# Running the mixture's shared tiles before and after its experts, with placement and combination beside them

## The diff under test

The three blocks become one. Shared tiles 0 to 11 run beside the placement, then the 72 expert tiles, then shared tiles 12 to 31 beside the combination of all 32. In that last part, step i computes shared tile 12 + i, then combines the shared tile before it straight from its buffer and, for i below 12, also tile i, whose `base` was stored earlier. The scatter and both gathers take their indices straight from the tables, without copies, and the scatters no longer wait on earlier ones. The normalization's last pass moves from VectorE to ScalarE, with a product on GpSimd and a small operation on VectorE added. Loops over shared and combined tiles are unrolled. The combination's buffers lie over the experts' gate and up weights. Expert tiles' computation is unchanged.

```diff
+COVER = 12
...
+    steps = []
+    for i in range(TT - COVER):
+        made = [(COVER + i - 1, False)] if i else []
+        if i < COVER:
+            made.append((i, True))
+        steps.append(made)
+    steps.append([(TT - 1, False)])
+    order = [what for step in steps for what in step]
+    assert sorted(t for t, _ in order) == list(range(TT))
+    return steps, {t: q for q, (t, _) in enumerate(order)}
...
+        y_g = gu_sb[:, 0:4, 0:2, :]
+        acc = gu_sb[:, 0:4, 2, :]
+        res = gu_sb[:, 0:4, 3, :]
+        b_t = gu_sb[:, 4:8, 0, :]
...
+            for t in range(COVER):
+                store_base(t)
+                load_tile(t + 4)
+                if t == COVER - 3:
+                    sp.wait_ge(scattered, 16 * 2 * TT)
+                    sp.dma_start(who_all[:], table.rearrange("(p n) a -> p (n a)", p=P)).then_inc(who_in, 16)
...
+            for i in range(2):
+                sp.wait_ge(base_out[i], 16 * (COVER // 2))
+            for t in range(4):
+                load_base(t)
+            for i in range(TT - COVER):
+                t = COVER + i
+                if i:
+                    for done, _ in COMBINE_STEPS[i - 1]:
+                        store(done)
+                    if t + 3 < TT:
+                        sp.wait_ge(base_done, t)
+                        load_tile(t + 3)
+                if i + 4 < COVER:
+                    sp.wait_ge(first_added, COMBINE_AT[i] + 1)
+                    load_base(i + 4)
+            for step in COMBINE_STEPS[TT - COVER - 1:]:
+                for done, _ in step:
+                    store(done)
...
             pool.wait_ge(placed, 1)
             pool.wait_ge(zeroed, 16)
-            def scatter(j, first):
-                for s in range(4):
-                    if not first:
-                        for v in range(2):
-                            pool.wait_ge(scattered[2 * s + v], 16 * j)
-                        pool.sem_inc(passed, 1)
-                    nc.gpsimd.tensor_copy(who[:, s:s + 1], token[:, bass.ds(4 * j + s, 1)]).then_inc(copied, 1)
-                    for v in range(2):
-                        nc.gpsimd.tensor_copy(index[:, 2 * s + v:2 * s + v + 1],
-                                              col_i[4][:, v, bass.ds(4 * j + s, 1)]).then_inc(copied, 1)
-                    pool.wait_ge(copied, 12 * j + 3 * s + 3)
+            pool.sem_inc(passed, 1)
+            for t in range(TT):
+                for v in range(2):
+                    nc.gpsimd.indirect_dma_start(
+                        table, bass.IndirectOffsetOnAxis(ap=col_i[4][:, v, t:t + 1].bitcast(U32), axis=0),
+                        token[:, t:t + 1], None).then_inc(scattered, 16)
+
+            pool.wait_ge(who_in, 16)
+            pool.sem_inc(passed, 1)
+            for t in range(NT):
+                if t >= 4:
+                    pool.wait_ge(et_ready, t - 3)
                     pool.sem_inc(passed, 1)
-                    for v in range(2):
-                        nc.gpsimd.indirect_dma_start(
-                            table, bass.IndirectOffsetOnAxis(ap=index[:, 2 * s + v:2 * s + v + 1].bitcast(U32), axis=0),
-                            who[:, s:s + 1], None).then_inc(scattered[2 * s + v], 16)
-
-            scatter(0, True)
-            with pool.Fori(1, TT // 4) as j:
-                scatter(j, False)
-            for i in range(8):
-                pool.wait_ge(scattered[i], 16 * (TT // 4))
+                nc.gpsimd.indirect_dma_start(
+                    x_g[:, t % 4, :], None, x2, bass.IndirectOffsetOnAxis(ap=who_all[:, t:t + 1].bitcast(U32), axis=0),
+                ).then_inc(xg_in[t % 4], 16)
+
+            order = sorted(COMBINE_AT, key=COMBINE_AT.get)
+
+            def gather(q):
+                for k in range(2):
+                    nc.gpsimd.indirect_dma_start(
+                        y_g[:, q % 4, k, :], None, y,
+                        bass.IndirectOffsetOnAxis(ap=pos[:, k, order[q]:order[q] + 1].bitcast(U32), axis=0),
+                    ).then_inc(y_in[q % 4], 16)
+
+            for s in range(4):
+                pool.wait_ge(y_out[s], EXPERT_SLOTS)
+            pool.sem_inc(passed, 1)
+            for q in range(4):
+                gather(q)
+            for q in range(TT):
+                s = q % 4
+                pool.wait_ge(var_made, q + 1)
+                nc.gpsimd.tensor_tensor(rstd[:, s, :], var_eps[:, s, :], minus_half[:], ALU.pow).then_inc(rstd_made, 1)
+                pool.wait_ge(rstd_made, 2 * q + 1)
+                nc.gpsimd.tensor_tensor(shift_by[:, s, :], minus_mean[:, s, :], rstd[:, s, :], ALU.mult).then_inc(rstd_made, 1)
+                if q + 4 < TT:
+                    gather(q + 4)
 
         @block.tensor
...
+            for t in range(COVER):
+                step(t, t == 0, t == COVER - 1)
...
+            expert_turn(0, 0)
+            down(COVER - 1)
+            pe.wait_ge(gu_in, 16 * 2 * E)
+            pe.wait_ge(expert_known, 1)
+            expert_pipeline(pe, expert_step)
+            turn(COVER)
+            expert_down(NT - 1, 3, expert_of(NT - 1))
+
+            for t in range(COVER, TT):
+                up(t)
+                if t < TT - 1:
+                    turn(t + 1)
+                if t > COVER:
+                    down(t - 1)
+                turn_hidden(t)
+            down(TT - 1)
...
+            def norm(t):
+                q = COMBINE_AT[t]
+                s = q % 4
+                act.wait_ge(rstd_made, 2 * q + 2)
+                nc.scalar.activation(res[:, s, :], res[:, s, :], ACT.Identity, bias=shift_by[:, s, :],
+                                     scale=rstd[:, s, :]).then_inc(normal, 1)
...
+            for i in range(TT - COVER):
+                t = COVER + i
+                gate(t)
+                if t < TT - 1:
+                    x_high(t + 1)
+                h_high(t)
+                if i:
+                    for made_tile, _ in COMBINE_STEPS[i - 1]:
+                        norm(made_tile)
+            for step in COMBINE_STEPS[TT - COVER - 1:]:
+                for made_tile, _ in step:
+                    norm(made_tile)
...
+            def finish(t):
+                dve.wait_ge(d_ready, t + 1)
+                if t < COVER and t >= 2:
+                    dve.wait_ge(base_out[t % 2], 16 * (t // 2))
+                if t >= COVER + 2:
+                    dve.wait_ge(first_added, COMBINE_AT[t - 2] + 1)
+                nc.vector.scalar_tensor_tensor(out=out_t[:, t % 2, :], in0=ps_d[:, t % 2, :], scalar=sgate_all[:, t:t + 1],
+                                               in1=x_t[:, t % 4, :], op0=ALU.mult, op1=ALU.add).then_inc(base_done, 1)
...
+            def combine(t, stored):
+                q = COMBINE_AT[t]
+                s = q % 4
+                dve.wait_ge(y_in[s], 32 * (q // 4 + 1))
+                if stored:
+                    dve.wait_ge(b_in[t % 4], 16 * (t // 4 + 1))
+                else:
+                    dve.wait_ge(base_done, t + 1)
+                nc.vector.scalar_tensor_tensor(out=acc[:, s, :], in0=y_g[:, s, 0, :], scalar=weights[:, 0, t:t + 1],
+                                               in1=b_t[:, t % 4, :] if stored else out_t[:, t % 2, :],
+                                               op0=ALU.mult, op1=ALU.add).then_inc(first_added, 1)
+                dve.wait_ge(first_added, q + 1)
+                if q >= 4:
+                    dve.wait_ge(out_done[s], 16 * (q // 4))
+                nc.vector.scalar_tensor_tensor(out=res[:, s, :], in0=y_g[:, s, 1, :], scalar=weights[:, 1, t:t + 1],
+                                               in1=acc[:, s, :], op0=ALU.mult, op1=ALU.add).then_inc(added, 1)
+                dve.wait_ge(added, q + 1)
+                nc.vector.bn_stats(stats[:, s, :], res[:, s, :]).then_inc(stats_made, 1)
+                dve.wait_ge(stats_made, q + 1)
+                nc.vector.bn_aggr(mv[:, s, :], stats[:, s, :]).then_inc(aggr_made, 1)
+                dve.wait_ge(aggr_made, q + 1)
+                nc.vector.tensor_scalar(minus_mean[:, s, :], mv[:, s, 0:1], -1.0, None, ALU.mult)
+                nc.vector.tensor_scalar(var_eps[:, s, :], mv[:, s, 1:2], EPS, None, ALU.add).then_inc(var_made, 1)
...
+            x_low(0)
+            first_choice()
+            for t in range(COVER):
+                hidden(t)
+                if t < COVER - 1:
+                    x_low(t + 1)
+                if t:
+                    finish(t - 1)
+                h_low(t)
+                if t == 0:
                     second_choice()
...
+                elif t == 1:
+                    running = count()
+                elif t == 2:
+                    positions(running)
+            finish(COVER - 1)
...
+            expert_pipeline(dve, expert_step)
+            x_low(COVER)
+            expert_y_copy(NT - 1, 3)
+
+            for i in range(TT - COVER):
+                t = COVER + i
+                hidden(t)
+                if t < TT - 1:
```

(299 more changed lines are left out.)

461 lines of the change are left out of this document (84 added, 377 removed).

## The program it belongs to

```python
x = _layernorm(x + attn(x))                      # x2, 4096 tokens of 512
scores = xf @ gate_w.T
ew, ei = jax.lax.top_k(scores, 2);  ew = softmax(ew)
x1 = silu(einsum('td,ehd->teh', xf, w_gate))     # expert hidden size 256
x3 = einsum('td,ehd->teh', xf, w_up)
expert_out = einsum('teh,edh->ted', x1 * x3, w_down)
routed = sum of the two chosen expert_out, weighted by ew
shared = silu(xf @ sh_gate.T) * (xf @ sh_up.T) @ sh_down.T     # hidden size 512
sgate = sigmoid(xf @ se_gate_w.T)
x = _layernorm(x + routed + sgate * shared)
```

## The kernel as it stood

| | |
|---|---|
| median of 3 runs | 2503.62 us (2502.05 to 2507.49) |
| the profiled execution | 2501.52 us, span 2499.3 us |
| busy: TensorE / VectorE / ScalarE / GpSimd | 2229.5 / 1147.2 / 826.9 / 503.3 us |
| mean granted clock of TensorE | 0.952 |

### Profiler output for the unedited kernel

One profiled execution on the slowest core, in us unless ns is written; L12 is line 12 of the kernel. 1 busy time (PEld: TensorE's weight loads), 2 busy tenths in 40 slices (PEclk: granted clock), 3 DMA queues, 4 the chain that ended last, 5 costly groups with the idle time before them and its releaser, 6 DMA issues. The chain is left out here.

```text
span 2499.3 us, 36604 instructions
## 1 busy us (share of the span) xinstructions
PE 2229.5 (89%) x10548; PEld 1209.4 (48%) x10549; DVE 1147.2 (46%) x2105; ACT 826.9 (33%) x1476; POOL 503.3 (20%) x742
## 2 busy tenths in 40 slices
PE   7999999999999999999999996899997999999200
PEld 5544545444445444445444333678884444444000
DVE  6655554555554555654555404543331222222466
ACT  2355452455452455552455543211111111111000
POOL 1001102102202102202000005056002121121465
PEclk9999999999999999999999998999998999999655
DMA  4222223022123023123022015611112222222465
GB/s 143 60 65 57 64 61 106 27 65 68 52 61 111 23 65 81 45 63 107 19 63 60 14 37 192 270 59 59 56 51 71 93 89 87 92 85 83 156 210 188
DMA packets 105074, 209.93 MB, mean 84 GB/s; under 512 B 30560, under 2 KB 31072, under 8 KB 103264
## 3 DMA queue, kind: packets, MB, share of 16 engines
q1 hardware_dynamic: 92000, 172.39, 23.1%
q0 software_dynamic: 12928, 35.70, 5.0%
HBM read 112.78 MB, written 44.37 MB: 63 GB/s over the span
## 5 line engine op out<-in xcount | busy, mean ns | idle before, releaser
L702 DVE TENSOR_REDUCE max_half<-ps_side 128x1 f32<-128x512 f32 x1024 | 660.9, 684 | 496.5 <-PE ps_side L488 488.9
L620 ACT ACTIVATE probs<-ps_s 128x512 f32<-128x512 f32 x1024 | 569.6, 596 | 545.0 <-PE ps_s L505 521.6
L505 PE MATMUL ps_s<-q_stack,k_stack 97*128 97x512 f32 x1024 | 461.5, 454 | 28.9 <-ACT probs L620 23.9
L488 PE MATMUL ps_side<-k_stack,q_stack 96*128 96x512 f32 x1024 | 399.6, 401 | 4.8 <-DVE res L744 2.6
L505 PEld LDWEIGHTS ps_s<-q_stack,k_stack 97*128 97x128 f32 x1024 | 192.3, 189 | 363.4 <-issue 211.5
L519 PE MATMUL ps_ctx<-probs,v_sb 128*32 128x512 f32 x2048 | 275.2, 610 | 0.0
L519 PE MATMUL ps_sum<-probs,ones 128*32 128x512 f32 x2048 | 266.6, 592 | 0.0
L1548 PE MATMUL pe_h<-gu_sb,xT_e 128*128 x576 | 264.3, 602 | 1.3 <-ACT xT_e L1595 0.8
L405 POOL TENSOR_TENSOR ctx_sb<-ctx_sb,res 128x512 f32<-128x512 f32 x32 | 41.1, 1285 | 945.1 <-DMA res<-inv_rows 945.1
L488 PEld LDWEIGHTS ps_side<-k_stack,q_stack 96*128 96x128 f32 x1024 | 195.5, 191 | 38.7 <-issue 6.7
L1548 PEld LDWEIGHTS pe_h<-gu_sb,xT_e 128*128 128x128 f32 x576 | 104.8, 192 | 110.3 <-issue 110.2
(11 more groups left out here) (190 smaller groups left out, 2382.8 us busy)
## 6 DMA issues: line engine op xcount, KB each, us to landing
y_slots<-y_t SPq DMA_DIRECT2D x72, 256.0 KB, 2.6
k_stack<-kq_hi SPq DMA_DIRECT2D x128, 128.0 KB, 2.4
q_stack<-kq_hi SPq DMA_DIRECT2D x128, 128.0 KB, 2.5
k_stack<-kq_lo SPq DMA_DIRECT2D x64, 128.0 KB, 2.4
q_stack<-kq_lo SPq DMA_DIRECT2D x64, 128.0 KB, 2.5
res<-inv_rows SPq DMA_DIRECT2D x128, 64.0 KB, 2.0
probs<-x SPq DMA_DIRECT2D x16, 512.0 KB, 5.0
x<-res SPq DMA_DIRECT2D x32, 256.0 KB, 2.0
```

The costliest lines, as they stand in the source:

```text
L488: nc.tensor.matmul(bank, q_stack[par][0:3 * HD, h, t * P:(t + 1) * P], k_stack[par][0:3 * HD, h, half * HALF:(half + 1) * HALF], start=Tru ...
L505: nc.tensor.matmul(ps_s[:, (loc * HG + h) % RING, :], k_stack[par][0:3 * HD + 1, h, kt * P:(kt + 1) * P], q_stack[par][0:3 * HD + 1, h, ha ...
L620: nc.scalar.activation(probs[:, loc % 2, h, :], ps_s[:, (loc * HG + h) % RING, :], ACT.Exp, scale=HD ** -0.5).then_inc(probs_ready, 1)
L702: nc.vector.reduce_max(max_half[:, u // 2, u % 2:u % 2 + 1], bank, AX.X).then_inc(side_free, 1)
```

## Timing with the edit

New time over old: 0.9364, so faster.

The changed kernel takes 2345.16 us (median of 4 runs, 2343.47 to 2345.71) beside 2503.61 us before: a ratio of 0.9364, 95% interval 0.9348 to 0.938, 158 us less.

What follows compares the result with a forecast made beforehand. TensorE sets the time until 2325.9 us, then GpSimd bounds the 173 us combination. Sum: 2503.6 - 173 + 10 (tail) + 8 (stalls) + 3 (handover) - 8 (gap) = 2344, shaded to 2340 us, range 2322 to 2358.

Steps and rivals of the forecast that it cites:

- The main cause: End of kernel: the GpSimd-bound combination, 173 us after TensorE's last expert product, goes under 20 shared tiles; saving 173 us.
- Stalls in the doubled steps: Twelve last-part steps combining two tiles: GpSimd needs 2 x 4 to 5 us against TensorE's 9.2; 8 us lost.
- The forecast's last shading: Whole-kernel sum lowered from 2344 to 2340 us, since buffer rings of four may absorb most GpSimd excess.
- the rings: In the combination under shared tiles, rings of four may absorb most of GpSimd's excess; sum lowered to 2340 us.
- The gap ahead of the experts: Between first shared tiles and experts: TensorE's idle time partly stays, scatters end 1690 to 1720 us; saving 0 to 17, taken 8.
- Tail and second handover: After the last product, about 10 us stay exposed; where experts hand over to the later shared tiles, 3 us are lost.
- The other side: Last part: fixed engine orders add combination to shared tile, 160 us back; scatters idle TensorE 20 us more; 2520 us; slower 0.02.

## Review

### Why the prediction was right, and where its terms were off

The forecast was 2340 us (2322 to 2358); 2345.16 us were measured. The main cause is the one it named: the combination of 32 tiles, bound by GpSimd and its gathers, ran for 173 us after TensorE's last product, and now runs under 20 shared tiles that TensorE computes anyway. 10.3 us stay visible. Shown by its undoing: with everything else of the change kept and only the combination put behind the shared tiles, the kernel took 2460.9 us, 116 us more.

**How much is overlap, how much is a cheaper combination.** The prediction did not part these. The kernel before with nothing but direct indices in its combination (its GpSimd loop unrolled for that) took 2454.3 us, 49 us less. The changed kernel without its overlap took about the same, 2460.9 us. So in the open the combination costs 5.0 us a tile with index copies, 3.3 us without them, and 3.6 us in the changed form, which has one GpSimd product more. Hidden, that difference nearly vanishes: with the index copies and their waits put back ahead of the combination's gathers the changed kernel took 2351.4 us, 6 us more (11 us more in the overlapped part of the profiled execution, which came to it 3.5 us earlier). With the index copies kept in the combination the change still brings 152 us; the two gains do not add. What the normalization's move to ScalarE is worth under cover was not run.

**Stalls in the doubled steps: 8 us allowed, none measured.** This term was mis-sized. It charged each combined tile 4 to 5 us of GpSimd, as if most of the 0.8 us idle ahead of each gather would stay. The trace has 0.98 us per gather, 0.24 us ahead, and 0.96 us for root and product: 3.4 us, 6.8 us of a 9.1 us step for two tiles. TensorE was busy 109.20 of 109.20 us over twelve steps. For VectorE 8.2 us a step with two tiles were forecast; it was busy 7.4 us a step over these twelve, which hold 23 combinations (eleven steps have two, not twelve). With the copies back, two tiles take 10.1 us of GpSimd's time, more than a step has, and then the stalls appear: TensorE idles up to 2.7 us in 20 us. It waits for VectorE's product for the shared tile, VectorE for ScalarE's gate, and ScalarE, 73.7 us in all, for GpSimd. The forecast's last shading, from 2344 to 2340 us because the rings would absorb GpSimd's excess, had nothing to absorb.

**The gap ahead of the experts: a saving of 8 us taken, under 1 us measured.** This step failed, though within its own bounds of 0 to 17 us. The 17 us were too much from the start: TensorE was idle 40 - 27.4 = 12.6 us between 1860 and 1900 us, and its last shared product ended at 1886.1 us, not near 1883. Scatters without copies from a tile earlier were expected to end between 1690 and 1720 us, and they ended at 1708.5 us. But the twelve tiles ran out at 1702.7 us, and the table's load and the first gather come after the last scatter. TensorE idled 13.1 us where it had idled 10.3 us before. The change had also put the last shared tile's twelve down products, 3.0 us before, behind that wait, and there they took 4.9 us: the granted clock was 0.50 at the end of the idle time (the lower level, 1.2 GHz) and 0.55 in the 6 us after it, and the first product took 0.78 us instead of 0.39. From the end of that tile's last transpose to the experts' first down product it took 29.0 us before and 28.2 us now. With two more tiles ahead of the experts the wait was gone: 2329.0 us, 16 us less. So it is the wait for the placement, and no fixed price of the handover. Moving the twelve products ahead of the wait was not run.

**Tail and second handover.** 10 us were expected after the last product and 10.3 us measured; 3 us were allowed between experts and shared tiles, and about 1.5 us of TensorE idle time measured there.

**Luck in the number.** The 8 us of stalls that did not come and the 7 us of the gap that were not saved cancel almost fully. That the sum of the terms, 2344 us, came within 2 us of the 2345.16 us measured is owed to this, and says nothing for either term.

**The other side.** That the fixed orders of the engines would make combination and shared tile add up (2520 us) did not happen. VectorE's order has the shared tile's operands ahead of the combinations in each step, and the gathers run four tiles ahead: the trace has no wait of VectorE for a gathered row in that part, where the kernel with the copies put back has 4.7 us of it.

### What to carry to other kernels

When a phase without matmuls trails the kernel, look for matmul work that does not need to come before it, hold it back, and interleave it; the check is each helper engine's sum per step against TensorE's step (here 6.8 us for GpSimd and 7.4 us for VectorE against 9.1 us), while a serial chain behind the last product stays as the tail. Small gains inside the hidden phase are then worth only what they buy in slack: 49 us in the open were 6 us under cover. Choose how much work to put in front of a dependent phase from the end of its whole chain (last scatter, table load, first gather), not from the end of its longest part, and see that no work that is ready stands behind the wait in an engine's order.

### What the runs showed of the hardware

- A 0.19 us copy of 128 indices and a wait on it ahead of an indirect DMA cost about 0.75 us: 0.8 us idle with them, 0.24 to 0.26 us without. Two of them a tile come to about the 1.5 us a tile by which the time fell (49 us over 32 tiles).
- GpSimd's row of a gather ends long before its data are there: for 128 rows of 2 KB of x2, 0.94 us busy and 3.3 us (median) from issue to landing. The Trainium skill's page "Perfetto Trace Analysis", section "DMA Instruction — SWDGE (GPSIMD)", says that the profiler's end of such an instruction is the end of descriptor generation and not of the data movement; the trace agrees. By the fit in "DMA: Bandwidth & Descriptors" of the Trainium skill, section "Anatomy of one DMA — SWDGE (gpsimd) path", 256 KB would take an estimated 2.6 us; the 3.3 us measured here decide.
- The gather of expert outputs took 0.98 us under TensorE's work and, in the open, 1.12 us in the changed form at 284 GB/s, 1.01 us in the old form without copies at 289 GB/s, and 1.17 us before at 211 GB/s. The rate of the transfers does not order these, and no run here tells what does.
- With its loops over shared and combined tiles unrolled and the copies gone, the changed program executes 1,590 instructions fewer (35,014 against 36,604), and in twelve steps of 9.1 us TensorE has no gap, so no cost of fetching unrolled code shows there.
